# Fewer finished tiles sent to DRAM and two a group, three f32 products kept on chip, more buffers for x and s, and W2's quarters summed one group later, in an eight-core attention and feed-forward layer

## The chip, the cores and the metric

The kernel runs on the eight cores of one Trainium2 chip. Each core computes 1024 of the 8192 tokens, with its own copy of all weights in DRAM, and no core waits for another. The time is that of the slowest core, in device microseconds; of the runs of the kernel before that are shown, the median is 1699.23 us (1699.48, 1699.23 and 1687.87).

The engines of a core are TensorE (PE; its weight loads are listed as PEld), VectorE (DVE), ScalarE (ACT), GpSimd (POOL) and SyncE (SP). Each runs its instructions in order, and a wait on a semaphore holds up everything behind it on that engine. Here POOL and SP issue nearly all transfers. POOL's change f32 in DRAM into bf16 on chip, and SP's move data as they are.

## What is computed

The reference, cut to what matters (x is 4 x 2048 x 2048, W1 and W3 are 8192 x 2048, W2 is 2048 x 8192):

```
xn = layernorm(x)
s  = attention(xn, Wq, Wk, Wv, Wo, rand_matrix)      # random-feature attention
hidden = silu(xn @ W1.T) * (xn @ W3.T)               # [tokens, 8192]
hidden = fwht(hidden)                                # Walsh-Hadamard over 8192
g   = silu(hidden @ W2.T)
out = x + s * g
```

## The kernel before

**Stages.** The attention runs first and leaves s in DRAM (SD). Then come 32 *groups* of the up stage (`for g in range(NPR)`), which make the 64 tiles of `hidden` (a tile, or u tile, is 128 rows x 1024 tokens in bf16, 256 KB), two a group. Then the down stage multiplies `hidden` with W2 in seven passes P5, P3, P2, P1, P6, P7, P4 (L379) of 256 matmuls each.

**Up stage.** A group multiplies by Strassen's scheme in Winograd's form, with 7 products for two weight matrices (z = 0 and 1), each 8 matmuls of 128x512: A11B11, A12B21, S2T2, S1T1, S3T3, S4B22, A22T4 (`product`, L904). POOL loads a group's weights as four transfers of 512 KB into W (W13, `load`, L640). Six places of 2048 columns of W take them in turn, so a load waits for the product that frees its place. DVE makes differences of the weights (`weight_sum`, L1361), adds products (`output_sum`, L1368), multiplies silu by the other branch (`gate`, L1385), and PE then multiplies each half of a u tile by a 128 x 128 Hadamard matrix (`hadamard`, L898), behind the waits on `gate`.

**Butterflies.** The rest of the Walsh-Hadamard transform is additions and differences of whole u tiles (`butterfly`, L1394 and L1395), taken in the order of `windows()`, up to six a group; the 31 of REST come after the last group. The last level, tile kp with tile kp + 32, is done in the down stage (`left_difference`, `top`, L1417 to L1428).

**What is sent to DRAM.** The tiles 0 to 31 are finished by the groups 19 to 21. SP stores all 32 into UD (`spill`, L498), each pair as soon as its butterfly is done, and `homes()` gives 23 of their places to later tiles (GIVEN; `gate` waits on the stores for them). From group 30 on, 64 half tiles come back (`load_left`, L505). NU = 42 places hold u tiles.

**W2.** Four of the seven passes need sums of W2's quarters. POOL loads all four quarters of 128 rows into PB (`load_quads`, L622, 1 MB on chip, two buffers); DVE adds them in place (`quad_sums`, L1402 to L1407); SP stores the sums into TD (`keep_sums`, L492, 1 MB), from which the passes load them later. Quarter set 0 is loaded ahead of the first group, set g + 1 in group g (L705), and set g is summed in group g. A load into PB waits for the store of the set two before it, and POOL's later weight loads wait behind it.

**End of the down stage.** Three products are kept in f32 to be added to later passes: P5 in XA, then written to DRAM (XD) so that P3 can use XA; P2 in XB. The eight output groups are finished per pass: `add_kept` (L1451) adds a kept product to a pass, ACT makes silu (`gate_out`, L1170), and `finish` (L1461, L1467) multiplies by s and adds x, with 3 places for x (XR) and 4 for s (SR), each x place being refilled only when the store from it has landed (`store`, L554 to L563). PE's next pass waits in each bank for `add_kept` (`bank_free`). SP brings XD back between the stores of the outputs 8 to 15 (L575 to L580).

Of the kernel before, what the change touches and what calls it, by code (L numbers as in the profile page):

```python
# [8 lines left out]
F32 = mybir.dt.float32  # L9
# [6 lines left out]
DM = 2048  # L16
# [50 lines left out]
NU = 42  # L67
XNTF_SLOT, PB_SLOT, XS_SLOT, TS_SLOT = 0, 58, 66, 78
# [37 lines left out]
def homes(taken, rest):  # L106

    where, home, moves = {}, [], {}
    spare, idle, stored = FIRST + 32, [FIRST + 33 + i for i in range(NU - 33)], []
# [9 lines left out]
    for g in range(NPR):  # L119
        for i, j in taken[g][0]:  # L120
            butterfly(i, j)
        for a in (2 * g, 2 * g + 1):
            if a < 32:
                where[a] = FIRST + a
# [13 lines left out]
def build_program():  # L138
# [29 lines left out]
    XD = nc.dram_tensor("XD", [8, 128, 512], F32)  # L168
# [7 lines left out]
    HOME, MOVES, STORED, GIVEN, RIGHT, SPARE = homes(TAKEN, REST)  # L176
    BF_ORDER = [pair for three in TAKEN for some in three for pair in some] + REST
    FREE_U = [slot for _, slot in STORED[GIVEN:]]
    LEFT = FREE_U + list(range(0, 8)) + list(range(70, 74)) + list(range(66, 70)) + list(range(8, 12)) + list(range(74, 77))
    NFREE = len(FREE_U)  # L180
    HANDED = {NA - GIVEN + n: n // 8 for n in range(GIVEN)}
    D_SLOT, S_SLOT = 12, 77
# [17 lines left out]
    d_xr = [sem(f"d_xr{i}") for i in range(3)]  # L200
    d_sr = [sem(f"d_sr{i}") for i in range(4)]
    d_xz, d_sz = sem("d_xz"), sem("d_sz")
    d_o = [sem(f"d_o{i}") for i in range(3)]
    d_oz = sem("d_oz")
    d_pb, d_ts = [sem(f"d_pb{i}") for i in range(2)], [sem(f"d_ts{i}") for i in range(2)]
    d_lc, d_la = [sem(f"d_lc{i}") for i in range(8)], [sem(f"d_la{i}") for i in range(8)]
    d_x5s, d_x5 = sem("d_x5s"), [sem(f"d_x5{i}") for i in range(8)]
# [11 lines left out]
    d_us = [sem(f"d_us{i}") for i in range(4)]  # L219
# [13 lines left out]
    sb("DTlow", [128, D_SLOT * TOK], BF16, ectx)  # L233
    XR = [sb(f"XR{i}", [128, 512], F32, ectx) for i in range(3)]
    SR = [sb(f"SR{i}", [128, 512], BF16, ectx) for i in range(2)]
    sb("DTmid", [128, (PB_SLOT - D_SLOT - 4) * TOK], BF16, ectx)
    XA = [sb(f"XA{i}", [128, 512], F32, ectx) for i in range(8)]
    sb("DTup", [128, (S_SLOT - PB_SLOT - 8) * TOK], BF16, ectx)
    SR += [sb(f"SR{i}", [128, 512], BF16, ectx) for i in range(2, 4)]
    XB = [sb(f"XB{i}", [128, 512], F32, ectx) for i in range(8)]  # L240
    ectx.close()
    XNTF = sb("XNTF", [128, NK * TOK], BF16)
# [46 lines left out]
    sb("Uhold", [128, NU * TOK], BF16, uctx)  # L289
# [94 lines left out]
    for kp in range(32):  # L384
        TOPS.append((LEFT[kp], RIGHT[32 + kp], spare))
        spare = LEFT[kp]
    DEAD = [new for _, _, new in TOPS]
    SILB = [DT[:, DEAD[i // 2] * TOK + i % 2 * 512:DEAD[i // 2] * TOK + i % 2 * 512 + 512] for i in range(8)]

# [16 lines left out]
    def last_s(b):  # L406

        return slot_ap(TOPS[b][1], 0, 512)
# [32 lines left out]
    def sync_program(sp):  # L441
# [56 lines left out]
        def spill(n):  # L498
            tile, slot = STORED[n]
            if n % 2 == 0:  # L500
                sp.wait_ge(s_bf, 2 * BF_ORDER.index((tile, tile + 16)) + 2)
            sp.dma_start(bass.AP(UD, tile * 128 * TOK, [[TOK, 128], [1, TOK]]),
                         slot_ap(slot, 0, TOK)).then_inc(d_us[n // 8], 16)

        def load_left(kp, half):  # L505
            sem = (d_la, d_lc)[half][kp // 4]
            sp.dma_start(slot_ap(LEFT[kp], half * 512, 512),
                         bass.AP(UD, kp * 128 * TOK + half * 512, [[TOK, 128], [1, 512]])).then_inc(sem, 16)

        spilled = 0  # L510
        for g in range(NPR):
            done = [pair for three in TAKEN[:g] for some in three for pair in some] + TAKEN[g][0] + TAKEN[g][1]
            while spilled < 32 and (STORED[spilled][0], STORED[spilled][0] + 16) in done:
                spill(spilled)
                spill(spilled + 1)
                spilled += 2
            if g == NPR - 2:
                for m in range(4):
                    sp.wait_ge(d_us[m], 128)
                for kp in range(NFREE):  # L520
                    load_left(kp, 1)
            if g == NPR - 1:
                sp.wait_ge(s_pr, MADE[g, 1, A12B21])
                for kp in range(NFREE, NFREE + 8):
                    load_left(kp, 1)
            keep_sums(g)
        sp.wait_ge(s_pr, MADE[NPR - 1, 1, S1T1])
        for kp in range(17, 25):
            load_left(kp, 1)
        sp.wait_ge(s_pr, MADE[NPR - 1, 1, S3T3])  # L530
        for kp in range(25, 29):
            load_left(kp, 1)
        sp.wait_ge(s_pr, MADE[NPR - 1, 1, S4B22])
        for kp in range(29, 32):
            load_left(kp, 1)
        for kp in range(32):
            load_left(kp, 0)
        for b in range(8):
            sp.wait_ge(s_ps, b + 1)
            sp.dma_start(bass.AP(XD, b * 128 * 512, [[512, 128], [1, 512]]), XA[b][:, :]).then_inc(d_x5s, 16)  # L540

        def load_x(o):
            tt, dc = out_at(o)
            to, done = (XR[o % 3], d_xr[o % 3]) if o < 24 else (XB[o % 8], d_xz)
            sp.dma_start(to[:, :], bass.AP(XFFN, tt * 128 * DM + dc * 512, [[DM, 128], [1, 512]])
# [1080 lines left out]
```

## Time and profile before

| what | value |
|---|---|
| median of the runs | 1699.23 us |
| the profiled execution, its own time | 1700.18 us |
| its span, slowest core (0) | 1698.6 us |
| the other cores | 1663.6 to 1687.3 us |
| PE busy | 1608.7 us (95%) |
| DVE busy | 992.3 us (58%) |
| ACT, POOL busy | 475.1 us, 204.7 us |
| share of the chain that ended last | PE 78%, DMA 14%, DVE 3% |
| up stage on core 0 | 448.6 to 1283.6 us |
| down stage on core 0 | 1283.6 to 1698.6 us |

A line of the page gives engine, line, operation, out<-in and count, then busy time and mean length, then the idle time before them and what ended it. PE is busy 95% of the span. What remains is a few waits, each of which has its place in the timeline, and the attention stage, which the change does not touch.

### The profile page before, as it was taken

Reading aid. Unit: us, or ns where it says so; the run is one execution under the profiler, and the core shown is the slowest. Engines: PE = TensorE matmul, PEld = TensorE weight load, DVE = VectorE, ACT = ScalarE, POOL = GpSimd, SP = SyncE. Lnnn points to the kernel's source line nnn. Section 1 sums busy time; section 2 is a strip of 40 time slices with the busy share of each in tenths; the row PEclk is TensorE's granted clock in tenths of the full one; section 3 lists DMA queues with packets and bytes.
Section 4 is the critical chain, followed back from the end, with each engine's and each line's share of the span. In section 5 each row is a group of like instructions: output and inputs, shape, how many; then the busy total and the mean of one; then the engine's idle time right before and its main releaser. Section 6 shows DMA issues by size and latency. Waiting matters only on the chain.

```text
span 1698.6 us, 24470 instructions; the slowest of 8 cores (1663.6 to 1698.6 us)
## 1 busy us (share of the span) xinstructions
PE 1608.7 (95%) x7568; PEld 736.0 (43%) x7568; DVE 992.3 (58%) x1644; ACT 475.1 (28%) x779; POOL 204.7 (12%) x374
## 2 busy tenths in 40 slices
PE   4999998899989999999999977999999999999988
PEld 2444443444434444444444433444444444434433
DVE  4577886541255765877577756787756950342032
ACT  2666672300123333333333322333330110110011
POOL 3111110000000101101001000110101212211110
PEclk9999999899999999999999998999999999999989
DMA  9887768474799999999999999999999999969993
GB/s 224 167 164 160 180 132 135 70 127 96 127 165 170 168 178 152 176 180 160 165 173 175 197 209 190 161 178 176 167 216 291 195 167 170 165 186 255 262 273 137
DMA packets 124349, 299.00 MB, mean 176 GB/s; under 512 B 20752, under 2 KB 37904, under 8 KB 118080
## 3 DMA queue, kind: packets, MB, share of 16 engines
q0 software_dynamic: 54816, 192.44, 66.4%
q1 hardware_dynamic: 69408, 105.00, 23.4%
q8 instruction: 66, 1.08, 0.3%
q14 instruction: 59, 0.48, 0.1%
HBM read 391.13 MB, written 56.72 MB: 264 GB/s over the span
## 4 chain that ended last, share of the span: by engine, by line
PE 78%; DMA 14%; DVE 3%; issue 2%; SPq 1%; ACT 1%; POOL 0%; DVEq 0%; ACTq 0%; POOLq 0%
PE p L935 41%; PE p L957 20%; PE p L746 6%; DMA W<-W 5%; PE p L884 5%; DMA XR<-XFFN 2%; DMA BC<-RD 2%; PE p L838 2%; PE p L898 2%; DMA RD<-NM 1%; PE p L762 1%; SPq L463 1%; DMA OUT<-XR 1%; DVE BN L1189 1%; DMA W<-WKQ 1%
## 5 line engine op out<-in xcount | busy, mean ns | idle before, releaser
L935 PE MATMUL p<-XNTF,W 128*128 128x512 bf16 x2048 | 473.6, 382 | 1.6 <-DVE SNX L1368 1.6
L957 PE MATMUL p<-W,DT 128*128 128x512 bf16 x1792 | 395.7, 383 | 12.0 <-DVE XA L1451 8.0
L935 PEld LDWEIGHTS p<-XNTF,W 128*128 128x128 bf16 x2048 | 201.5, 98 | 247.3 <-issue 9.3
L957 PEld LDWEIGHTS p<-W,DT 128*128 128x128 bf16 x1792 | 176.1, 98 | 231.2 <-issue 23.7
L935 PE MATMUL p<-XS,W 128*128 128x512 bf16 x1024 | 236.7, 379 | 0.0
L746 PE MATMUL p<-XNTA,W 128*128 128x512 bf16 x768 | 177.2, 385 | 2.0 <-ACT XNTA L1035 1.4
L935 PEld LDWEIGHTS p<-XS,W 128*128 128x128 bf16 x1024 | 100.2, 98 | 120.8
L640 POOL DMA_DIRECT2D W<-W x128 | 67.6, 529 | 668.5 <-PE p L935 600.5
L1394 DVE TENSOR_TENSOR DT<-DT 128x1024 bf16<-128x1024 bf16 x160 | 110.3, 690 | 18.8 <-ACT DT L1103 9.0
L1361 DVE TENSOR_TENSOR W<-W 128x1024 bf16<-128x1024 bf16 x160 | 104.3, 684 | 25.1 <-DMA W<-W 21.1
L746 PEld LDWEIGHTS p<-XNTA,W 128*128 128x128 bf16 x768 | 75.3, 99 | 92.1 <-issue 7.6
L1395 DVE TENSOR_TENSOR DT<-DT 128x1024 bf16<-128x1024 bf16 x160 | 109.5, 684 | 0.0
L1103 ACT CAST DT<-p 128x512 bf16<-128x512 f32 x128 | 74.9, 585 | 89.2 <-PE p L898 89.2
L1116 ACT COPY p<-p 128x512 f32<-128x512 f32 x64 | 36.5, 570 | 223.0 <-PE p L935 223.0
L1385 DVE TENSOR_TENSOR DT<-SIL,p 128x512 bf16<-128x512 bf16 x64 | 43.9, 687 | 91.6 <-PE p L935 91.5
L1368 DVE TENSOR_TENSOR SNX<-SNX,p 128x512 f32<-128x512 f32 x64 | 43.9, 686 | 89.7 <-PE p L935 88.6
L884 PE MATMUL p<-W,MIXT 128*128 128x512 bf16 x384 | 83.0, 379 | 0.0
L1467 DVE TENSOR_TENSOR XR<-XR,SR 128x512 f32<-128x512 f32 x24 | 16.6, 693 | 102.6 <-DMA XR<-XFFN 101.6
L898 PE MATMUL p<-DT,H128s 128*128 128x512 bf16 x128 | 48.9, 382 | 25.8 <-DVE DT L1385 25.8
L762 PE MATMUL p<-W,XNTA 128*128 128x512 bf16 x256 | 64.3, 399 | 7.8 <-DVE VT L1254 7.8
L1437 DVE TENSOR_TENSOR DT<-DT 128x512 bf16<-128x512 bf16 x32 | 13.6, 426 | 99.5 <-PE p L957 96.5
L1333 DVE TENSOR_TENSOR STG<-p,BOB 128x512 bf16<-128x512 f32 x32 | 22.1, 691 | 75.7 <-PE p L884 65.1
(113 smaller groups left out, 1568.0 us busy)
## 6 DMA issues: line engine op xcount, KB each, us to landing
W<-W POOLq DMA_DIRECT2D x128, 512.0 KB, 9.9
PB<-W2U POOLq DMA_DIRECT2D x32, 1024.0 KB, 15.9
TD<-PB SPq DMA_DIRECT2D x32, 1024.0 KB, 19.5
W<-TD POOLq DMA_DIRECT2D x64, 512.0 KB, 8.5
W<-W2U POOLq DMA_DIRECT2D x48, 512.0 KB, 13.2
W<-WKQ POOLq DMA_DIRECT2D x24, 512.0 KB, 9.1
BC<-RD SPq DMA_DIRECT2D x48, 256.0 KB, 7.3
W<-WO POOLq DMA_DIRECT2D x16, 512.0 KB, 10.6
```

What stands on the lines that cost most here:

```text
L640: g.dma_start(wslot(n, 0, 2048), bass.AP(src, j * 128 * 2048, [[2048, 128], [1, 2048]])).then_inc(d_w[slot_of(n)], 16)
L746: ins = t.matmul(P[2 + u % 2][:, :], wslot(n, k * 128, 128), free(XNTA, c * 4 * DM + k * 128, (DM, 4), (1, 128), row=NK * TOK), start=(k = ...
L762: ins = t.matmul(P[2 + gs % 2][:, :], XNTA[:, tt * DM + k * 128:tt * DM + k * 128 + 128], wslot(n, (k % 4) * 512, 512), start=(k == 0), st ...
L884: ins = t.matmul(P[WB[r]][:, :], MIXT[:, m * 1024 + r * 128:m * 1024 + r * 128 + 128], wslot(n, (m % 4) * 512, 512), start=(m == 0), stop= ...
L898: t.matmul(P[6 + w % 2][:, :], H128[:, :], u_home(a, tc * 512, 512), start=True, stop=True).then_inc(s_h, 1)
L935: ins = t.matmul(P[b][:, :], w, x_part(p, k), start=(k == 0 and p in (A11B11, S1T1)), stop=(k == 7), skip_group_check=True)
L957: return t.matmul(P[DB[b]][:, :], stationary(r, kp, b // 2), w, start=(kp == 0 and r in (P5, P1, P2)), stop=(kp == 31), skip_group_check=True)
L1103: a.copy(u_home(2 * g + h, tc * 512, 512), P[6 + w % 2][:, :]).then_inc(s_he, 1)
L1361: v.tensor_tensor(out, one, two, op=ALU.subtract).then_inc(s_tw, 1)
L1368: v.tensor_tensor(kept, kept, P[bank(g, p, z)][:, :], op=ALU.add).then_inc(s_cc, 1)
L1394: v.tensor_tensor(slot_ap(new, 0, TOK), one, two, op=ALU.add).then_inc(s_bf, 1)
L1395: v.tensor_tensor(two, one, two, op=ALU.subtract).then_inc(s_bf, 1)
```

## The change

1. Two more places for u tiles (84 and 85), so 44 tiles stay; the places given to later tiles are 21 (GIVEN), and only those 21 of the 32 finished tiles are stored. They go two a group, from group 19 to group 29, whatever is finished earlier. The other 11 stay where they are and come first in the order of the inner dimension of the down stage (`K_ORDER`; the host permutes W2's rows alike). 42 half tiles are loaded instead of 64.
2. Quarter set g is loaded in group g and summed in group g + 1; the last set is summed behind the last gates. Nothing of W2 is loaded ahead of the first group.
3. P5 is kept in XA, P3 in XB and P2 in XC, which lies in the first halves of 16 u places that are free by then. XD and its 16 transfers are gone.
4. x has 5 places instead of 3, refilled two stores behind; s has 16 places, in u places that are free by then, filled at the end of P2. The x of the outputs 24 to 31 is loaded after output 15, not after output 7.

```
-NU = 42
+U_SLOTS = tuple(range(16, 58)) + (84, 85)
+FIRST_SPILL = 19
+NXR = 5
...
-    HANDED = {NA - GIVEN + n: n // 8 for n in range(GIVEN)}
+    STAYED = STORED[GIVEN:]
+    GONE = STORED[:GIVEN]
+    K_ORDER = [tile for tile, _ in STAYED + GONE]
+    LEFT = [slot for _, slot in STAYED] + LANDS
+    HANDED = {NA - GIVEN + n: n // 2 for n in range(GIVEN)}
...
+    KEPT = (P2, P3, P5)
+    EARLY = sorted(right for _, right, _ in TOPS[:16])
+    XC = [two_halves(EARLY[2 * b], EARLY[2 * b + 1]) for b in range(8)]
+    def kept_tile(r, b):
+        return {P5: XA, P3: XB, P2: XC}[r][b]
...
+    def s_tile(o):
+        return slot_ap(TOPS[16 + o % 16][1], 0, 512)
...
         for g in range(NPR):
-            done = [pair for three in TAKEN[:g] for some in three for pair in some] + TAKEN[g][0] + TAKEN[g][1]
-            while spilled < 32 and (STORED[spilled][0], STORED[spilled][0] + 16) in done:
-                spill(spilled)
-                spill(spilled + 1)
-                spilled += 2
-            if g == NPR - 2:
-                for m in range(4):
-                    sp.wait_ge(d_us[m], 128)
-                for kp in range(NFREE):
-                    load_left(kp, 1)
...
-            keep_sums(g)
+            for n in (2 * (g - FIRST_SPILL), 2 * (g - FIRST_SPILL) + 1):
+                if 0 <= n < GIVEN:
+                    spill(n)
+            if g > 0:
+                keep_sums(g - 1)
...
+        load_left(31, 1)
+        keep_sums(NPREP - 1)
+        for j in range(NSTAY, 32):
+            load_left(j, 0)
-        for b in range(8):
-            sp.wait_ge(s_ps, b + 1)
-            sp.dma_start(bass.AP(XD, b * 128 * 512, [[512, 128], [1, 512]]), XA[b][:, :]).then_inc(d_x5s, 16)
...
-            if 1 <= o < 22:
-                sp.wait_ge(d_o[(o - 1) % 3], 16 * ((o - 1) // 3 + 1))
-                load_x(o + 2)
-            if o + 4 < 24:
-                load_s(o + 4)
+            if o >= 2 and o - 2 + NXR < 24:
+                sp.wait_ge(d_o[(o - 2) % NXR], 16 * ((o - 2) // NXR + 1))
+                load_x(o - 2 + NXR)
+            if o < 16:
+                load_s(o + 16)
-        sp.wait_ge(s_dn, 16)
-        for o in range(3):
+        sp.wait_ge(s_dn, 8 * (P3 + 1))
+        for o in range(NXR):
             load_x(o)
-        for o in range(4):
+        sp.wait_ge(s_dn, 8 * (P2 + 1))
+        for o in range(16):
             load_s(o)
-        for o in range(8):
+        for o in range(16):
             store(o)
         for last in range(24, 32):
             load_x(last)
-            load_s(last)
-        for b in range(8):
-            sp.wait_ge(s_gl, 8 + b + 1)
...
-            sp.dma_start(XA[b][:, :], bass.AP(XD, b * 128 * 512, [[512, 128], [1, 512]])).then_inc(d_x5[b], 16)
-            store(8 + b)
...
-        load_quads(0)
...
-            if h == 0 and z == 1 and pair + 1 < NPREP:
-                load_quads(pair + 1)
+            if h == 0 and z == 1 and pair < NPREP:
+                load_quads(pair)
...
             for i, j in TAKEN[g][1]:
                 butterfly(i, j)
-            quad_sums(g)
+            if g > 0:
+                quad_sums(g - 1)
...
         gate(NPR - 1, 1, 0)
+        quad_sums(NPREP - 1)
         for i, j in REST:
```

On SP, these are the rows from the last stores of W2's sums (TD) ahead of the finished tiles to the tiles' return, in the kernel before (UD is where finished tiles go; DT<-UD brings them back; xN is a row N times):

```order
36 L494 DMA TD<-PB 128x4x1024 x19
37 L502 DMA UD<-DT 128x1024 x10
38 L494 DMA TD<-PB 128x4x1024
39 L502 DMA UD<-DT 128x1024 x12
40 L494 DMA TD<-PB 128x4x1024
41 L502 DMA UD<-DT 128x1024 x10
42 L494 DMA TD<-PB 128x4x1024 x9
43 L507 DMA DT<-UD 128x512 x9
```

The same place on SP in the change, from the first stored tiles on:

```order
36 L513 DMA TD<-PB 128x4x1024 x18
37 L521 DMA UD<-DT 128x1024 x2
38 L513 DMA TD<-PB 128x4x1024
39 L521 DMA UD<-DT 128x1024 x2
40 L513 DMA TD<-PB 128x4x1024
41 L521 DMA UD<-DT 128x1024 x2
```

Where ten, twelve and ten tiles stood together between two stores of sums, two stand now, and eleven times (the last time one).

On POOL, these are the transfers around the first group in the kernel before (W<-W are the weights of the up stage, PB<-W2U a quarter set):

```order
74 L640 DMA W<-W 128x2048 x6
75 L625 DMA PB<-W2U 128x4096
76 L640 DMA W<-W 128x2048 x2
77 L625 DMA PB<-W2U 128x4096
78 L640 DMA W<-W 128x2048 x4
```

And in the change:

```order
74 L643 DMA W<-W 128x2048 x8
75 L628 DMA PB<-W2U 128x4096
76 L643 DMA W<-W 128x2048 x4
77 L628 DMA PB<-W2U 128x4096
78 L643 DMA W<-W 128x2048 x4
```

The seventh and eighth weight transfer now stand ahead of every quarter set.

On SP again, these are the rows around the store of output 8 in the kernel before, the first of pass P6's outputs (OUT<-XR); XB<-XFFN and DT<-SD bring x and s of the last eight outputs, XA<-XD a kept product, XR and SR x and s of a later output:

```order
86 L545 DMA XB<-XFFN 128x512
87 L551 DMA DT<-SD 128x512
88 L545 DMA XB<-XFFN 128x512
89 L551 DMA DT<-SD 128x512
90 L579 DMA XA<-XD 128x512
91 L557 DMA OUT<-XR 128x512
92 L545 DMA XR<-XFFN 128x512
93 L551 DMA SR<-SD 128x512
```

And in the change the rows from the store of output 15 on, the last of that pass:

```order
107 L566 DMA OUT<-XR 128x512
108 L555 DMA XR<-XFFN 128x512
109 L560 DMA DT<-SD 128x512
110 L555 DMA XB<-XFFN 128x512 x8
111 L566 DMA OUT<-XR 128x512
112 L555 DMA XR<-XFFN 128x512
```

The eight transfers of x for the last outputs have moved from ahead of output 8 to behind output 15, and nothing comes from XD any more.

## Rows read from the trace of the kernel before

**Rows 1.** Spans and granted clocks of the cores, two of eight.

```profile
core 0: 1698.6 us, clock 0.980
core 1: 1680.1 us, clock 0.987
```

**Rows 2.** Waits of PE on core 0 from 440 us: total us, times, longest.

```profile
PE p L898 <- DVE DT L1385: 25.8, 5, 10.2
PE p L957 <- DVE XA L1451: 8.0, 2, 5.5
PE p L957 <- DVE XB L1451: 3.9, 2, 3.6
```

**Rows 3.** Timeline of PE: first S2T2 product of groups 0, 3 and 4.

```profile
455.52 1.89 PE L935 MATMUL p<-XS,T2z 128*128 128x512 bf16 x8
...
541.18 1.89 PE L935 MATMUL p<-XS,T2z 128*128 128x512 bf16 x8
566.22 1.89 PE L935 MATMUL p<-XS,T2z 128*128 128x512 bf16 x8
```

**Rows 4.** Timeline of POOL in group 0: start, length, what, idle before.

```profile
457.96 0.53 POOL L625 DMA_DIRECT2D PB<-W2U  x1 [7.60 <-DMA SD<-STG]
458.52 1.08 POOL L640 DMA_DIRECT2D W<-W  x2
```

**Rows 5.** Timeline of DVE in group 0, quarter sums and the next group's weights.

```profile
467.92 0.69 DVE L1402 TENSOR_TENSOR PB<-PB 128x1024 bf16<-128x1024 bf16 x1 [11.44 <-DMA PB<-W2U]
...
475.18 0.69 DVE L1361 TENSOR_TENSOR W<-W 128x1024 bf16<-128x1024 bf16 x1 [2.91 <-DMA W<-W]
```

**Rows 6.** Timeline of PE: S2T2 of groups 21 and 23, a wait between.

```profile
991.84 1.89 PE L935 MATMUL p<-XS,T2z 128*128 128x512 bf16 x8
...
1017.92 0.58 PE L898 MATMUL p<-DT,H128s 128*128 128x512 bf16 x1 [10.16 <-DVE DT L1385]
...
1065.60 1.89 PE L935 MATMUL p<-XS,T2z 128*128 128x512 bf16 x8
```

**Rows 7.** Timeline of POOL: the quarter set loaded last before the second wait.

```profile
1021.18 0.53 POOL L625 DMA_DIRECT2D PB<-W2U  x1 [25.77 <-DMA TD<-PB]
```

**Rows 8.** Line 494: landing of the TD store issued at 980.3 (group 20).

```profile
DMA to landing us min/median/max: 40.3/40.3/40.3
```

**Rows 9.** Line 640: landing of weight pairs issued at 915.5, 965.6 and 990.7.

```profile
DMA to landing us min/median/max: 6.6/7.4/8.3
...
DMA to landing us min/median/max: 11.1/11.6/12.2
...
DMA to landing us min/median/max: 20.5/20.6/20.7
```

**Rows 10.** DMA queues of 857:882, then 982:1020: packets, MB, share of 16 engines.

```profile
q0 software_dynamic: 713, 3.14, 82.5%
q1 hardware_dynamic: 464, 0.92, 10.0%
...
q0 software_dynamic: 720, 3.15, 56.4%
q1 hardware_dynamic: 2323, 4.32, 48.3%
```

**Rows 11.** Timeline of PE on core 1, group 20: its wait there.

```profile
977.83 0.38 PE L898 MATMUL p<-DT,H128s 128*128 128x512 bf16 x1 [2.31 <-DVE DT L1385]
```

**Rows 12.** Timeline of PE: passes P6 and P7, then P4, first matmuls left out.

```profile
1509.43 114.33 PE L957 MATMUL p<-W,DT 128*128 128x512 bf16 x511 [0.22 <-DVE XB L1451]
...
1635.92 55.48 PE L957 MATMUL p<-W,DT 128*128 128x512 bf16 x249 [2.46 <-DVE XA L1451]
```

**Rows 13.** Timeline of DVE between P7 and P4: outputs 10 and 23.

```profile
1597.51 0.69 DVE L1467 TENSOR_TENSOR XR<-XR,SR 128x512 f32<-128x512 f32 x1 [25.41 <-DMA XR<-XFFN]
...
1635.08 0.69 DVE L1451 TENSOR_TENSOR XA<-XA,p 128x512 f32<-128x512 f32 x1 [2.36 <-DMA XA<-XD]
```

**Rows 14.** Timeline of DVE: first butterfly of REST, first difference for P3.

```profile
1290.21 0.69 DVE L1394 TENSOR_TENSOR DT<-DT 128x1024 bf16<-128x1024 bf16 x1 [5.60 <-ACT DT L1103]
...
1333.37 0.42 DVE L1417 TENSOR_TENSOR DT<-DT 128x512 bf16<-128x512 bf16 x1
```

**Rows 15.** A stretch of P4's start: length, PE busy, granted clock, DMA share, GB/s.

```profile
1630.00:1636.00 6.00, 3.48 (x7) 0.50 0.90 246
```

More of the change, by code:

```diff
@@ L108, in homes @@
     where, home, moves = {}, [], {}
-    spare, idle, stored = FIRST + 32, [FIRST + 33 + i for i in range(NU - 33)], []
+    spare, idle, stored = U_SLOTS[32], list(U_SLOTS[33:]), []
     def butterfly(i, j):
@@ L123, in homes @@
             if a < 32:
-                where[a] = FIRST + a
+                where[a] = U_SLOTS[a]
             elif idle:
@@ L218, in build_program @@
     s_silu, s_gate = sem("s_silu"), sem("s_gate")
-    d_us = [sem(f"d_us{i}") for i in range(4)]
+    d_us = [sem(f"d_us{i}") for i in range((GIVEN + 1) // 2)]
     s_pt, s_tp = sem("s_pt"), sem("s_tp")
@@ L232, in build_program @@
     ectx = contextlib.ExitStack()
[L233 to L236, printed above, removed]
+    DF = sb("DF", [128, NSLOT * 512], F32, ectx)
+    ectx.close()
+    ectx = contextlib.ExitStack()
+    sb("DTa", [128, 12 * TOK], BF16, ectx)
+    XR = [sb(f"XR{i}", [128, 512], F32, ectx) for i in range(4)]
+    sb("DTb", [128, 42 * TOK], BF16, ectx)
     XA = [sb(f"XA{i}", [128, 512], F32, ectx) for i in range(8)]
-    sb("DTup", [128, (S_SLOT - PB_SLOT - 8) * TOK], BF16, ectx)
-    SR += [sb(f"SR{i}", [128, 512], BF16, ectx) for i in range(2, 4)]
+    sb("DTc", [128, 9 * TOK], BF16, ectx)
+    XR += [sb("XR4", [128, 512], F32, ectx)]
     XB = [sb(f"XB{i}", [128, 512], F32, ectx) for i in range(8)]
     ectx.close()
+    XR, XA, XB = ([tile[:, :] for tile in some] for some in (XR, XA, XB))
     XNTF = sb("XNTF", [128, NK * TOK], BF16)
@@ L502, in spill @@
             sp.dma_start(bass.AP(UD, tile * 128 * TOK, [[TOK, 128], [1, TOK]]),
[L503 to L510, printed above, removed]
[L511 to L526 removed]
+                         slot_ap(slot, 0, TOK)).then_inc(d_us[n // 2], 16)
@@ new lines, in load_left @@
+        def load_left(j, half):
+            sem = (d_la, d_lc)[half][j // 4]
+            sp.dma_start(slot_ap(LEFT[j], half * 512, 512),
+                         bass.AP(UD, K_ORDER[j] * 128 * TOK + half * 512, [[TOK, 128], [1, 512]])).then_inc(sem, 16)
+        for g in range(NPR):
+            for n in (2 * (g - FIRST_SPILL), 2 * (g - FIRST_SPILL) + 1):
[3 more added lines that the diff above has]
+                keep_sums(g - 1)
+        for m in range(len(d_us)):
+            sp.wait_ge(d_us[m], 16 * min(2, GIVEN - 2 * m))
@@ L527, in sync_program @@
+        sp.wait_ge(s_pr, MADE[NPR - 1, 1, A12B21])
+        for j in range(NSTAY, NSTAY + 8):
+            load_left(j, 1)
         sp.wait_ge(s_pr, MADE[NPR - 1, 1, S1T1])
-        for kp in range(17, 25):
-            load_left(kp, 1)
+        for j in range(NSTAY + 8, NSTAY + 16):
+            load_left(j, 1)
         sp.wait_ge(s_pr, MADE[NPR - 1, 1, S3T3])
-        for kp in range(25, 29):
-            load_left(kp, 1)
+        for j in range(NSTAY + 16, NSTAY + 20):
+            load_left(j, 1)
@@ L963, in ready @@
             if r == P5:
-                if kp % 4 == 0:
-                    t.wait_ge(d_lc[kp // 4], 64)
+                if kp >= NSTAY and (kp == NSTAY or kp % 4 == 0):
+                    t.wait_ge(d_lc[kp // 4], 16 * len(range(max(NSTAY, kp // 4 * 4), kp // 4 * 4 + 4)))
+                if kp == 0:
+                    t.wait_ge(s_bf, 2 * FIRST_DONE)
             elif r == P3:
@@ L1531, in build_program, with k_order @@
     return nc
+def k_order():
+    _, _, stored, given, _, _ = homes(*windows())
+    return [tile for tile, _ in stored[given:] + stored[:given]]
 def own_rows(core):
```

107 lines of the change are left out of this document (46 added, 61 removed).

## The prediction

> **What bounds the kernel now.** The spans of the cores come first: the time is core 0's, 1698.6 us of span, and 1.6 us lie around it (1700.18 us). That execution is 0.95 us above the median of the runs shown, so a change of its span carries over to the median as it is. The next core is 18.5 us shorter [rows 1], so core 0 is read, and the others must be looked at once core 0 has become shorter.
>
> The list of what PE waited for comes next, since PE is busy 95% of the span. In the up and down stages it waits for DVE alone: 25.8 us for `gate` ahead of the Hadamard matmuls, 8.0 us for `add_kept` with XA and 3.9 us with XB [rows 2]. A wait's own length is less than what it costs, because PE runs slowly after it; so the cost is read from PE's timeline as the distance of equal places. Regular groups are 25.04 us apart, from 541.18 to 566.22 [rows 3], and a group has 116 matmuls (14 products of 8, 4 Hadamard ones), 0.2159 us each. Three stretches are longer than that.
>
> Start of the up stage: three groups take 541.18 - 455.52 = 85.66 us instead of 75.12 [rows 3]: **10.5 us lost**. Two quarter sets stand at the head of POOL's queue, and the weight pair for group 1 is issued between them [rows 4]. DVE has to sum a set in group 0, waits 11.44 us for it until 467.92, and begins its second weight difference only at 475.18, after a further wait for the weights [rows 5].
>
> Groups 21 and 22: two groups take 1065.60 - 991.84 = 73.76 us instead of 50.08: **23.7 us lost** [rows 6]. DVE's gate is late there because weights are late, and the weights are late because of SP. Ten to twelve finished tiles stand ahead of a store of sums on SP's queue. That store landed 40.3 us after its issue [rows 8], the next quarter set waits for it and held POOL for 25.77 us [rows 7], and the weights behind it are issued late and all together. A pair takes 6.6 to 8.3 us to land in a regular group, 11.1 to 12.2 in group 20, about 20.6 in group 21 [rows 9].
>
> From P7 to P4: P6 and P7 end at 1509.43 + 114.33 = 1623.76, and P4 at 1635.92 + 55.48 = 1691.40 [rows 12]. A pass is 256 x 0.2159 = 55.3 us, so P4 could end at 1679.0: **12.4 us lost**, of which 8.0 is the wait and the rest DVE's pace and a clock of 0.50, the lower level of 1.2 GHz, which was granted after PE had stood idle [rows 15]. DVE is late since output 10 waited 25.41 us for its x, with every later output behind it, and since the last product comes back from XD late [rows 13].
>
> **The change, part by part.**
>
> *Quarter sets one group later.* The second weight pair of group 1 now stands first. Issued at about 458 and landed in 6.6 to 8.3 us as in a regular group [rows 9], it is there at 466 to 467, not 475. PE comes to the Hadamard matmul 15.9 us after S2T2 (1017.92 - 10.16 - 991.84 [rows 6]), in group 0 at 471.4. Between lie two differences, a sum and the gate, four DVE instructions of 0.69 us, 2.8 us in all. The wait is gone, and so is that for the sums. The weights of group 2 still run beside a quarter set, so I leave 1 us: gain **9.5** (bounds 0 and 10.5).
>
> *Stores two a group.* The block of ten and twelve tiles is gone, and a store of sums has at most 0.5 MB beside it. The 23.7 us go entirely; what the spread costs stands apart. SP's queue moves 4.32 MB in 48.3% of 38 us, 4.25 us a MB, while crowded, and POOL's 3.15 MB in 56.4%, 6.8 us a MB; a regular group has 82.5% and 10.0% of 25 us, 23.1 us of 25 [rows 10]. The 0.5 MB add 2.1 us: 25.2 us of work in a group of 25.04, just full. The lower bound is nothing: in group 20, with its twelve tiles, weights landed after 11.1 to 12.2 us [rows 9] and PE of core 0 did not wait. The upper bound is core 1's 2.31 us at the same place [rows 11], in all of the 10.5 groups: 24 us. I take **4** as a loss, nearer to the lower end, as two tiles are a sixth of what group 20 carried. No gain below nothing is to be had here, since a group without waits is PE's own work.
>
> *Given places and places 84, 85.* A gate waits for the store of its pair, issued two groups or more, 50 us, ahead; even the 40.3 us of [rows 8] would fit. Nothing. The 22 half-tile loads that go away lie beside full PE: nothing, neither gain nor loss.
>
> *Last sums behind the last gates.* Four DVE instructions of 0.69 us, 2.8 us, come in ahead of REST, where DVE stood idle for 5.60 us [rows 14]. Behind them REST and the differences for P3 are queued. P3 begins at 1283.6 + 55.3 = 1338.9, and its first difference at 1333.37 [rows 14]; so even without that idle time 5.5 us of cover remain. Should the last quarter set land more than some 5 us too late, each further us is one of PE. I take nothing. On SP, the return of the first halves stands behind the last store of sums; P3's differences need them about 60 us later.
>
> *Three kept products, more places.* Transfers of 2 MB to XD and 2 MB back go. x of the outputs 8 to 10 is issued behind the stores 5 to 7, in P6, 40 us ahead of its use; x of 11 and 12 waits for stores that landed long before, and only 13 to 15 form a chain of store, landing and load. The eight x of the last outputs, which ran into that chain before, come behind output 15. So the 12.4 us go: gain **12.4** (bounds 0 and 12.4). P2's copy into two halves and `add_kept` from them move as many elements as before: nothing, up to one DVE instruction of 0.69 us at the start of P6. The wait of 3.9 us ahead of P6 stays; its cause is in P1's last differences, which are untouched. Behind P4 nothing changes: 1698.6 - 1691.4 = 7.2 us.
>
> **The sum.** 1698.6 - 9.5 - 23.7 - 12.4 + 4 = 1657.0 us of span, and with 1.6 around it 1658.6, **1659 us**. Core 1 would have to gain under 23.1 us to be the slowest then; it, too, has the waits of the groups 20 to 22, so I expect it close below.
>
> **Rivals.**
>
> *The spread stores cost weights in every group.* For it: DMA is already at 23.1 of 25 us, and core 1 waited in the group with twelve tiles and no blocked POOL. It gives 24 us instead of 4: 1679 us. Against it: PE of core 0 took that group without a wait. The Trainium skill, "DMA: Bandwidth & Descriptors", section "Queues, rings and completion order", says that a DMA engine goes round the queues that have work, packet by packet. By that rule a store on SP's queue takes turns with the weights in whichever group it runs, and eleven groups are disturbed where three were: this rival's 1679. The trace agrees that weights land later beside stores, 11.1 to 12.2 us against 6.6 to 8.3. Chance 0.16.
>
> *The wait ahead of P4 stays.* The chain of stores and loads for the outputs 13 to 15 takes longer than P7, or the last eight x now collide with P4. For it: one load of x took over 25 us [rows 13]. Against it: that one ran into sixteen others, now gone from there. 1659 + 12.4 = 1671 us, chance 0.08.
>
> *The start gains nothing*, as the weights of group 1 are late for another reason (POOL waited 7.60 us for the stores of s before all of this [rows 4]). 1659 + 9.5 = 1668 us, chance 0.06.
>
> *Slower: POOL is held in eleven groups.* Stores of tiles sit between the stores of sums; if these land so late that the quarter set holds POOL as at 1021.18, then each of eleven groups loses 11.8 us (half of 23.7): 1655 + 130 = 1785 us. By proportion of 25.77 us held to 11.8 lost, it is slower than before from about 8 us held in each group on. Against it: 0.5 MB is 2.1 us of the queue, not ten tiles. Chance 0.03.
>
> *Several of the first three together*, 1682 to 1699: chance 0.05.
>
> **How the numbers follow.** The forecast has 0.62. Within 1% (17 us, about what a measurement of this kernel can tell from no change) means 1682 to 1716. Faster by more: the forecast, the wait ahead of P4, the start, and 0.10 of the spread stores, 0.86 together. Within: 0.06 of the spread stores and 0.05 for several, 0.11. Slower: 0.03. The range goes up to 1680, the rival of the spread stores. Downward, no cost of the stores and the whole of the start give 1653.6, and the runs of before reach 11.4 us under their median; I take 1645.
>
> **What would show it.** Right: S2T2 25.04 us apart from group 1 on and through the groups 19 to 31; no wait of PE longer than 1 us ahead of a Hadamard matmul; a quarter set that holds POOL for a few us at most; P4 ending 55 us after P7; no XA in PE's waits. The spread stores show as weight pairs that land after 12 us in the groups 19 to 29 and short waits for `gate` in most of them. The prediction is wrong if PE's loss in those groups exceeds 20 us, if DVE still waits for x between P7 and P4, or if another core, with a later start of the up stage, ends after core 0.

## The result, and the profile after

The change takes 1670.83 us, against 1699.36 us for the kernel before (medians of all executions): a ratio of 0.9852, with a 95% interval of 0.9818 to 0.9885. The profiled execution took 1672.06 us. In a later series the change took 1653.4 us against 1683.39 us, 0.9828 [0.9792, 0.9864]. The experiments below ran in three series on two chips; the chip of this first series is not on record. Since both kernels are some 16 us faster in the later series, experiments are compared by ratios within one series, and by the stretches of their profiles. Ratios and losses leave out executions, and in one profile below two cores, whose die ran at a lower clock.

The spans after, to hold against [rows 1]:

```profile
core 0: 1661.4 us, clock 0.992
core 1: 1652.7 us, clock 0.993
...
core 3: 1670.5 us, clock 0.991
```

The slowest core is now core 3, not core 0. What PE waited for there from 440 us on (total, times, longest), to hold against [rows 2]:

```profile
PE p L900 <- DVE DT L1388: 10.4, 5, 3.5
PE p L959 <- DMA W<-W2U: 6.9, 7, 1.4
PE p L959 <- DVE DF L1451: 4.1, 3, 3.6
```

The wait for XA is gone. The one that stood at XB [rows 2] is there with 3.6 us as before (P2 is kept in XC now, which the profile calls DF). The wait for `gate` has shrunk and not vanished. A new one has come: W2's own weights, 6.9 us in seven pieces.

**Start of the up stage.** PE, POOL and DVE of core 0, as in [rows 3], [rows 4] and [rows 5]; first PE's S2T2 in the groups 0 and 3:

```profile
443.65 1.89 PE L937 MATMUL p<-XS,T2z 128*128 128x512 bf16 x8
...
518.76 1.89 PE L937 MATMUL p<-XS,T2z 128*128 128x512 bf16 x8
```

Three groups take 75.11 us, which is three times 25.04: nothing is lost. POOL issues the weight pair ahead of the only quarter set:

```profile
445.62 1.08 POOL L643 DMA_DIRECT2D W<-W  x2 [7.11 <-PE p L937]
446.69 0.54 POOL L628 DMA_DIRECT2D PB<-W2U  x1
```

DVE waits 1.83 us for the weights, ends the gate early enough, and adds the first quarters at 470.84, in group 1, without a wait:

```profile
455.68 0.69 DVE L1364 TENSOR_TENSOR W<-W 128x1024 bf16<-128x1024 bf16 x1 [1.83 <-DMA W<-W]
...
470.84 0.69 DVE L1405 TENSOR_TENSOR PB<-PB 128x1024 bf16<-128x1024 bf16 x1
```

**Groups 19 to 29.** The distances of S2T2 from group 18 to 31, less 13 x 25.035 us, are what is lost there: 18.6, 15.3, 20.9, 14.3, 17.4, 17.9, 16.4 and 13.1 us on the cores 0 to 7, in the mean 16.7. In the kernel before it was 23.4 in the mean, and 23.7 on core 0. On core 3, group 21 takes 30.02 us:

```profile
976.48 1.89 PE L937 MATMUL p<-XS,T2z 128*128 128x512 bf16 x8
...
995.91 0.58 PE L900 MATMUL p<-DT,H128s 128*128 128x512 bf16 x1 [3.52 <-DVE DT L1388]
...
1006.50 1.89 PE L937 MATMUL p<-XS,T2z 128*128 128x512 bf16 x8
```

POOL is held there ahead of the quarter sets, as at [rows 7] but in small portions that grow to a stall and then start again:

```profile
930.69 0.53 POOL L628 DMA_DIRECT2D PB<-W2U  x1 [3.27 <-DMA TD<-PB]
...
958.79 0.53 POOL L628 DMA_DIRECT2D PB<-W2U  x1 [6.05 <-DMA TD<-PB]
...
986.48 0.53 POOL L628 DMA_DIRECT2D PB<-W2U  x1 [8.86 <-issue]
...
1008.21 0.53 POOL L628 DMA_DIRECT2D PB<-W2U  x1 [0.69 <-DMA TD<-PB]
```

Two stretches of seven groups each on core 3, without tiles and with them (length, busy time of PE, PEld, DVE, ACT and POOL, granted clock, DMA share, GB/s):

```profile
707.00:882.00 175.00, 175.00 (x813) 79.32 (x812) 121.53 (x193) 56.36 (x99) 18.46 (x35) 1.00 0.96 168
957.00:1132.00 175.00, 166.72 (x757) 74.48 (x756) 128.23 (x207) 52.10 (x91) 17.42 (x33) 0.98 1.03 176
```

The share of the DMA engines is at its limit in the second. The transfers of the same two stretches, first without tiles, then with (count, KB each, median us to landing):

```profile
W<-W POOLq DMA_DIRECT2D x28, 512.0 KB, 8.9
TD<-PB SPq DMA_DIRECT2D x7, 1024.0 KB, 18.4
...
W<-W POOLq DMA_DIRECT2D x26, 512.0 KB, 14.3
TD<-PB SPq DMA_DIRECT2D x7, 1024.0 KB, 25.9
```

**Down stage.** PE of core 3 in P5 and P3 (and what of P2 follows without a gap), in P2 and P1, and from P6 to the end of P4:

```profile
1264.45 129.66 PE L959 MATMUL p<-W,DT 128*128 128x512 bf16 x600
1394.52 24.49 PE L959 MATMUL p<-W,DT 128*128 128x512 bf16 x112 [0.41 <-DMA W<-W2U]
1420.36 34.69 PE L959 MATMUL p<-W,DT 128*128 128x512 bf16 x160 [1.34 <-DMA W<-W2U]
...
1492.34 0.38 PE L959 MATMUL p<-W,DT 128*128 128x512 bf16 x1 [3.64 <-DVE DF L1451]
...
1493.53 169.28 PE L959 MATMUL p<-W,DT 128*128 128x512 bf16 x766 [0.22 <-DVE DF L1451]
```

P6, P7 and P4 run in one row without a gap, 766 matmuls. In [rows 12] 12.2 us lay between the end of P7's row and the start of P4's, with two waits and only P4's first seven matmuls in them. The gaps are ahead of it now. SP issues two bursts, which were not in P2 and P1 in this form before:

```profile
1370.02 3.57 SPq L555 DMA_DIRECT2D XR<-XFFN  x5
1427.50 19.32 SPq L560 DMA_DIRECT2D DT<-SD  x16
```

W2's weights that were issued at 1342.86, 1391.20 and 1448.69 (ahead of the bursts, behind the first, behind the second) land so:

```profile
DMA to landing us min/median/max: 14.1/14.1/14.1
...
DMA to landing us min/median/max: 22.3/22.3/22.3
...
DMA to landing us min/median/max: 27.9/27.9/27.9
```

The eight places of W give a lead of eight loads of 3.45 us, 27.6 us. At 27.9 it is used up. POOL also issued two of these loads some 4.5 us behind that pace, at 1371.45 and 1427.54, which takes as much from the lead; the kernel before has such gaps as well. Two of the seven waits, 0.41 and 1.34 us, came before s was issued at 1427.50. Core 5 took the same two bursts and never waited: its loads landed in 9.2 to 10.7 us ahead of them and in 20.0 at most behind. So the bursts add 10 to 14 us to a landing on both cores, and whether PE waits hangs on where the landings stood before; why core 3's were longer is open. The down stage, from the last S2T2 to the end, takes 429.4 us on core 3, against 419.8 on core 5, which had no such wait.

### The profile page after: what moved, and what is told of

It reads as the page before. It is cut to its first block, busy times and chain, and to the rows that moved or that the text cites. A ratio compares the mean times of both kernels' runs of the same rounds, so it can differ in the third digit from the quotient of the medians.

```text
span 1670.5 us, 24397 instructions; the slowest of 8 cores (1649.4 to 1670.5 us)
## 1 busy us (share of the span) xinstructions
PE 1602.1 (96%) x7568; PEld 734.2 (44%) x7568; DVE 991.4 (59%) x1644; ACT 475.5 (28%) x779; POOL 204.8 (12%) x374
## 3 DMA queue, kind: packets, MB, share of 16 engines
q8 instruction: 66, 1.08, 0.3%
## 4 chain that ended last, share of the span: by engine, by line
PE 77%; DMA 14%; DVE 4%; issue 2%; SPq 1%; ACT 1%; POOL 0%; DVEq 0%; POOLq 0%; ACTq 0%
PE p L937 42%; PE p L959 19%; PE p L886 5%; PE p L748 5%; DMA W<-W 4%; DMA W<-W2U 4%; DMA BC<-RD 3%; PE p L840 2%; PE p L900 2%; DMA RD<-NM 1%; PE p L764 1%; SPq L482 1%; DVE BN L1192 1%; DVE NM L1248 1%; DMA W<-WKQ 1%
## 5 line engine op out<-in xcount | busy, mean ns | idle before, releaser
L959 PE MATMUL p<-W,DT 128*128 128x512 bf16 x1792 | 392.8, 381 | 11.1 <-DMA W<-W2U 6.9
L1463 DVE TENSOR_TENSOR XR<-XR,DT 128x512 f32<-128x512 f32 x24 | 16.6, 693 | 80.3 <-DMA XR<-XFFN 78.4
L1135 ACT ACTIVATE SIL<-SNY 128x512 bf16<-128x512 f32 x32 | 20.2, 630 | 147.7 <-DVE SNY L1371 147.7
## 6 DMA issues: line engine op xcount, KB each, us to landing
W<-TD POOLq DMA_DIRECT2D x64, 512.0 KB, 10.5
```

What stands on the lines that cost most here:

```text
L959: return t.matmul(P[DB[b]][:, :], stationary(r, kp, b // 2), w, start=(kp == 0 and r in (P5, P1, P2)), stop=(kp == 31), skip_group_check=True)
```

## The experiments

All are variants of the changed kernel. "Loss of the groups 19 to 29" is always the excess from S2T2 of group 18 to 31, as above.

**The change itself, again, in a later series.** No edit.

> The change itself, unaltered, beside the three others on one chip. The change's first profile lost 13 to 21 us in the groups 19 to 29 and up to 6.9 us on W2U weights in P2 and P1; kernels like it on another chip lost 4 to 10 us and, where s came late, nothing on W2U. Theory (both losses belong to the change): no loss in the groups 0 to 3, some loss in the groups 19 to 29 on every core (4 to 21 us), W2U waits of 1 to 7 us on several cores; 1655 to 1670 us. Rival (they belong to that one execution): under 4 us in the groups 19 to 29, no W2U waits; about 1648 us.

Measured: 0.9828 [0.9792, 0.9864]. Nothing is lost in the groups 0 to 3 on any core, as in the first profile. Loss of the groups 19 to 29: 4.4 to 10.6 us, mean 8.2. W2U waits on three cores, 0.6, 1.2 and 4.7 us. Both losses belong to the change, as expected. Their size depends on the chip or the execution: 8.2 here, 16.7 in the first profile.

**No tile is stored.** The kernel leaves out the stores and the waits on them, and what is loaded back comes from the tensor of s in the same sizes, so its output is not the reference's.

```
-            for n in (2 * (g - FIRST_SPILL), 2 * (g - FIRST_SPILL) + 1):
-                if 0 <= n < GIVEN:
-                    spill(n)
```

> The change without any store of finished tiles; what is loaded back comes from another tensor in DRAM (s) with the same sizes, so the output is not the reference's. Theory of bytes: the groups 19 to 31 are 25.04 us apart throughout and the loss of 14 to 21 us is gone, 1652 to 1657 us. If the loss came from the moved quarter sets and not from the stores, it stays, and the time stays at 1671.

Measured: 0.9748 [0.9718, 0.9777]. The groups 19 to 29 lose 0.0 us on all eight cores. Core 7 in the stretch of the seven groups:

```profile
957.00:1132.00 175.00, 175.00 (x813) 79.36 (x811) 139.79 (x222) 56.62 (x98) 18.47 (x35) 1.00 0.98 168
```

Without the stores the whole loss is gone. DMA is nearly full without them.

**Every second tile is stored**, 11 tiles, one a group. The places of the other ten are filled from the tensor of s, so this output, too, is not the reference's.

```
-                if 0 <= n < GIVEN:
+                if 0 <= n < GIVEN and n % 2 == 0:
```

> The change with every second of the 21 tiles left out of the stores (11 are stored, one a group; the others' places are filled on return from the tensor of s, so the output is not the reference's). Theory of bytes with a fixed price: half the loss, 7 to 10 us in the groups 19 to 31. If DMA has some room in a group and only what is over it costs, less than 4 us.

Measured: 0.9778 [0.974, 0.9816]. The loss is 0.0 or 0.1 us on seven cores and 1.7 on one. The same row on core 7:

```profile
957.00:1132.00 175.00, 175.00 (x813) 79.36 (x811) 140.52 (x225) 56.61 (x98) 18.46 (x35) 1.00 1.02 177
```

So half of the tiles cost next to nothing and the whole of them 7 to 17 us (7.1 and 7.4 in two kernels on this experiment's own chip, below): no fixed price a MB, but a room that is used up. The DMA share doesn't tell how much room is left. On core 7 it was 0.98 without tiles, and seven tiles more, 1.8 MB, still went through in the same 175 us. Seven groups without tiles move 168 GB/s x 175 us = 29.4 MB, and fourteen tiles of 0.262 MB make it 33.1. Core 3 of the change moved 176 GB/s, by which 33.1 MB take 188 us, and its groups of that stretch lost 5.0 + 1.9 + 5.0 = 11.9 us. These figures agree because they are one: the rate is that of the lengthened stretch. It doesn't show that 176 is the most that could have gone through.

**Three tiles a group**, in seven groups instead of eleven.

```
-            for n in (2 * (g - FIRST_SPILL), 2 * (g - FIRST_SPILL) + 1):
+            for n in range(3 * (g - FIRST_SPILL), 3 * (g - FIRST_SPILL) + 3):
```

> Three tiles stored a group instead of two, in seven groups (19 to 25) instead of eleven: the same 21 tiles, 5.25 MB. Theory (a group has room for some stores, about 0.4 MB, and what is above it is lost): 0.75 - 0.4 = 0.35 MB too much in seven groups, 2.45 MB, against 0.1 x 10.5 = 1.05 MB for two: the loss of the groups 19 to 29 is about double the change's on this chip. Rival 1 (a fixed price a MB): the same loss as the change, in fewer groups. Rival 2 (each group with stores pays once for its disturbance): seven elevenths of the change's loss.

Measured: 0.9863 [0.9814, 0.9911], a loss of 6.6 to 14.9 us, mean 10.5, against 8.2 for the change in the same series. That is 1.28 times, not double and not seven elevenths: nearest to the first rival, whose fixed price the half stores exclude. So a room of 0.4 MB that each group has for itself doesn't fit. A room that several groups share would fit both experiments; it was not tried by itself.

**The tiles as soon as they are finished**, as the kernel before did it, but 21 of them.

```
-            for n in (2 * (g - FIRST_SPILL), 2 * (g - FIRST_SPILL) + 1):
-                if 0 <= n < GIVEN:
-                    spill(n)
+            done = [pair for three in TAKEN[:g] for some in three for pair in some] + TAKEN[g][0] + TAKEN[g][1]
+            while spilled < GIVEN and (STORED[spilled][0] - STORED[spilled][0] // 16 * 16, STORED[spilled][0] % 16 + 16) in done:
+                spill(spilled)
+                spilled += 1
```

> The change, with its 21 finished tiles stored as soon as they are finished (in the groups 19 to 21) and not two a group. Theory of bytes: what PE loses in the groups 19 to 31 is a price per MB stored, about 3 us (23.7 us for 8 MB before, 14 to 21 us for 5.25 MB in the change), whatever the pace; the groups 19 to 31 then lose 14 to 21 us here as well, but in two groups instead of five or six, and the time stays within 4 us of 1671. Theory of pace: a block holds POOL, the spread does not; then the loss is 23 us or more, and the time 1678 to 1685.

Measured: 0.9885 [0.9817, 0.9954]. On six cores the loss is 10.7 to 11.4 us, mean 11.0, nearly all in group 21; neither theory expected so little. PE and POOL of core 2:

```profile
991.35 0.59 PE L902 MATMUL p<-DT,H128s 128*128 128x512 bf16 x1 [7.46 <-DVE DT L1390]
```

```profile
993.14 0.53 POOL L630 DMA_DIRECT2D PB<-W2U  x1 [24.02 <-issue]
```

The block is back, and POOL is held for 24.02 us, nearly as long as at [rows 7]. But it costs 11.0 us. Kernels on this experiment's own chip that spread the same 21 tiles over eleven groups (s behind P1, and three x places, below) lost 7.4 and 7.1 in the mean, so the spreading is worth some 4 us there. What it is worth to have 21 tiles in the block and not 32 is not shown. The 32 cost 23.4 us, but in the first series, where the change, too, lost twice as much as later (16.7 against 8.2); by that proportion, an estimate, 32 tiles would have cost some 11.5 us here.

**A tile store waits for the store of sums ahead of it to land**, so that it can't delay POOL's next quarter set.

```
+            if g >= FIRST_SPILL and 2 * (g - FIRST_SPILL) < GIVEN:
+                sp.wait_ge(d_ts[g % 2], 16 * (g // 2))
```

> The change, with each pair of stored tiles issued only when the store of the sums before it has landed. If PE's loss in the groups 19 to 31 comes from POOL being held by late stores of sums (held 3 to 9.6 us a group on core 3), POOL is held no longer than in regular groups, weights are issued on time, and the loss falls from 14 to 21 us to under 6; 1657 to 1663 us. If it is bytes, the stores run beside the weight pair that is needed soonest instead, and the loss stays at 12 us or more; 1667 to 1675 us.

Measured: 0.9826 [0.9788, 0.9863], a loss of 1.3 to 23.9 us, mean 11.6. The loss stays. But POOL was held no less: the longest hold ahead of a quarter set is 7.8 to 16.4 us on the eight cores, against 7.8 to 11.5 in the two kernels named above, and a store of sums still took up to 31.9 us to land. The edit did not bring about what it was meant to, so whether the loss comes through POOL being held, or through weights that land later, stays open.

**Part 2 undone:** set 0 is loaded ahead of the first group, set g + 1 in group g, and set g is summed in group g.

```
+        load_quads(0)
...
-                load_quads(pair)
+                load_quads(pair + 1)
...
-                quad_sums(g - 1)
+            quad_sums(g)
...
-                keep_sums(g - 1)
+            keep_sums(g)
```

> The change with its second part undone: set 0 of W2's quarters is loaded ahead of the first group again, set g + 1 in group g, and summed in group g + 1's own place as before. If the start's 10.5 us came from the two sets ahead of the weights, the first three groups take 83 to 86 us again instead of 75.1 (S2T2 of group 0 to group 3), PE waits for gate in group 0, and the time is 8 to 11 us above the change's 1670.8. If the weights of group 1 were late for another reason, the first three groups stay near 75 us and the time near 1671 us.

Measured: 0.9828 [0.9798, 0.9858]. The groups 0 to 3 lose 3.2 to 9.0 us, mean 5.9 (in the kernel before 7.1). DVE of core 0 waits for the quarter set again, as in [rows 5]:

```profile
459.13 0.69 DVE L1404 TENSOR_TENSOR PB<-PB 128x1024 bf16<-128x1024 bf16 x1 [10.52 <-DMA PB<-W2U]
```

So the gain at the start is part 2's. But the groups 19 to 29 lose only 1.1 to 6.3 us here, mean 3.6, and the ratio is that of the change in its later series: the 8 to 11 us by which the time was expected to rise did not come.

**Part 2 undone, and s loaded behind P1.** The edit above, and that of the next experiment.

> Part 2 undone (set 0 ahead of the first group, each set summed in the group after its load as before) and the 16 s loads behind P1 instead of P2. Theory (the later sums gain only the start, and cost nothing in the groups 19 to 29; s late takes the W2U waits away): 3 to 9 us lost in the groups 0 to 3, in the groups 19 to 29 as much as the change on this chip, no W2U wait; within 5 us of the change, since 3 to 9 us come back and up to 7 us go. Rival (the later sums crowd the groups 19 to 29): its loss there is under half of the change's, and it is 5 to 10 us faster than the change.

Measured: 0.986 [0.983, 0.989]. The start loses 4.3 to 8.9 us, mean 6.4, the groups 19 to 29 0.8 to 7.6, mean 3.8, under half of the change's 8.2 in the same series; the rival of the crowding has its sign, though not its time. No W2U wait. Core 0 in the seven groups:

```profile
957.00:1132.00 175.00, 174.50 (x809) 78.97 (x808) 137.43 (x222) 55.94 (x98) 18.46 (x35) 1.00 1.03 185
```

Core 0 moved 185 GB/s here and lost 1.4 us; the change's core 0 moved 180 in that series, and lost 8.7. The rate is again that of a stretch that had to wait less, and why it had to is open. In group 18 of core 0, both kernels issue the same transfers at the same distance from S2T2 (0.49, 1.01, 13.01 and 23.80 us on POOL).

**s behind P1 instead of P2.**

```
-        sp.wait_ge(s_dn, 8 * (P2 + 1))
+        sp.wait_ge(s_dn, 8 * (P1 + 1))
         for o in range(16):
             load_s(o)
```

> The change, with the first 16 tiles of s loaded after pass P1 instead of after P2. If PE's new waits for W2's weights in P2 and P1 (6.9 us on core 3, 4.9 on core 2, 4.1 on core 4) come from these 2 MB beside transfers that are at their limit, those in P1 go, the slowest core gains 4 to 7 us and the time is 1664 to 1668 us; the ends of the outputs 0 to 7 come later without being waited for. If the lead of the weights was lost earlier (the tiles' return, x after P3), the waits stay and the time is 1671.

Measured: 0.9807 [0.9757, 0.9856]. No W2U wait on any core, and a down stage of 419.5 to 422.1 us; PE waits for nothing new. Whether the time falls by the 4 to 7 us expected is not shown, as the change itself was not run in that series. The groups 19 to 29 lose 7.4 us in the mean.

**Three x places instead of five**, each refilled one store behind.

```
-NXR = 5
+NXR = 3
```

> The change, with 3 places for x, refilled one store behind as before, instead of 5. If three places made the outputs late, DVE waits for x between P7 and P4 until after P7's end, PE waits ahead of P4 for XA 3 to 9 us, and the time is 5 to 12 us above the change's. If not, there is no wait and the time is 1671.

Measured: 0.9796 [0.9746, 0.9846], a loss of the groups 19 to 29 of 7.1 us in the mean. No wait ahead of P4 on any core, and no W2U wait. So the number of x places is not what freed the way to P4; what is left for that is the XD trip, the eight x loads, which moved, and the places for s, sixteen instead of four.

**Three x places and s behind P1.** Both edits.

> Candidate: the change with the 16 s loads behind P1 and three x places instead of five (so three x transfers and no s transfer run beside P2 and P1). Theory (s and the burst of x crowd W2's weights): no W2U wait on any core, the down stage 419 to 421 us on all cores, 3 to 8 us faster than the change on this chip. Rival (W2U weights are late through something else, or DVE then waits for s in P6): the waits stay or new ones of 3 us and more for s stand ahead of P7, and the time is that of the change within 2 us.

Measured: 0.9844 [0.9806, 0.9882], no W2U wait, a down stage of 419.5 to 421.5 us (419.5 to 425.1 for the change in the same series, the longest on the core that waited 4.7 us for W2U). The waits go, but the 3 to 8 us expected don't show in the ratio: the down stage is 0.8 us shorter in the mean over the cores and 3.6 on the worst one, and the interval is wider than that.

**The XD trip put back**: XA is written to XD behind P5 and comes back between the stores of the outputs 8 to 15.

```
+            sp.dma_start(bass.AP(XD, ...), XA[b]).then_inc(d_x5s, 16)
...
+            sp.dma_start(XA[b], bass.AP(XD, ...)).then_inc(d_x5[b], 16)
+            store(8 + b)
```

> The change, with the trip of the kept product P5 to DRAM and back put in again (8 stores after P5, 8 loads between the stores of the outputs 8 to 15, and add_kept waiting for them); the values are the same. If this trip made the wait ahead of P4, PE waits there for XA again, 5 to 9 us, and the time is 8 to 13 us above the change's. If it was the three places for x or the x of the last outputs, no wait appears and the time is 1671 to 1674.

Measured: one execution, 1657.37 us, so no interval and no verdict on the time. PE's waits on core 0:

```profile
PE p L970 <- DVE DF L1465: 4.3, 4, 3.6
PE p L970 <- DMA W<-W2U: 2.7, 2, 2.5
PE p L970 <- DVE XA L1465: 2.4, 1, 2.4
```

XA is waited for again on three cores (2.4, 1.8 and 0.4 us; in the kernel before on five, 1.1 to 9.5, and 8.0 on core 0), less than the 5 to 9 us expected, and W2U on all eight (0.6 to 6.5 us). So XD alone is a part of the lost 12.4 us, not all of it; neither the eight x of the last outputs, which stay behind output 15 here, nor the places for s were tried alone. The kernel before had that trip and no wait for W2U, so the trip alone doesn't make one; with the bursts of x and s it has the most.

Over all profiles with five x places and s behind P2, 28 of 72 cores have a W2U wait (8 of them with the XD trip); with s behind P1, none of 24. That the two bursts lengthen the landings is shown by the rows of core 3 and core 5. That s is needed for most of the waits is made likely by the none of 24. It is not shown more firmly, as kernels that are equal in P2 and P1 had W2U waits on none of eight cores in two profiles and on six in another; and the kernel with three x places and s behind P2 had none either.

No version is shown to beat the change: the best ratios, 0.9796 and 0.9807, have intervals that overlap with its 0.9828.

## Why the prediction was right or wrong

The forecast of 1659 us was 12 us too low, inside its range of 1645 to 1680. Its terms, for core 0 and for the core that turned out the slowest:

| term (us) | predicted, core 0 | after, core 0 | after, core 3 |
|---|---|---|---|
| S2T2 of group 0 | 455.5 | 443.65 | 450.71 |
| 31 groups of 25.035 | 776.1 | 776.1 | 776.1 |
| lost in the groups 0 to 3 | 1 | 0.0 | 0.0 |
| lost in the groups 3 to 31 | 4 | 19.3 | 14.3 |
| last S2T2 to the end | 420.3 | 422.4 | 429.4 |
| span | 1657 | 1661.4 | 1670.5 |

*Quarter sets one group later.* Right: all of the start came back, and with part 2 undone it went again. The whole 10.5 us were to be had on core 0, as no wait remained for the 1 us that was kept back. What the prediction did not see is that the loss in the groups 19 to 29 is about 4 us larger with this part than without it, so that its net worth is some 2 us, an estimate from the means of the cores in the later series (6.4 gained, 8.2 - 3.8 lost).

*Stores two a group.* The block that was to go did go, and what it did has shrunk: the longest landing of a store of sums in the groups 18 to 31 is 30.7 us on any core (40.3 in [rows 8]), the longest hold of POOL ahead of a quarter set 14.0 us, on core 5 (25.77 in [rows 7]). Two things were wrong. All of the 23.7 us were put down to the block and its order, and nothing to the number of tiles, which matters for stores that are spread: 11 of them cost next to nothing, 21 cost 7 us on the same chip. And the term for the spread stores was mis-sized: it was taken as 4, and measured as 14 to 19 in the table, 8.2 in the mean of the cores in the later series. The prediction had worked out 25.2 us of work in a group of 25.04 from [rows 10], "just full", and then chose a value near nothing because core 0 had once passed a crowded group without a wait. The rows fit a lead of the weights on which one such group can live and which eleven in a row use up: on core 3 the first loss falls in group 21, the third with tiles. The upper bound, 24 us, held. This is the rival of the spread stores, between its price and the forecast's. The Trainium skill, "DMA: Bandwidth & Descriptors", section "Queues, rings and completion order", says that an engine goes round the queues with work packet by packet. The trace agrees in so far as weights land in 14.3 us beside tiles and in 8.9 without; the taking of turns itself is not seen in these rows.

*The given places, fewer half-tile loads, the last sums behind the last gates.* Right: PE of core 3 runs 600 matmuls in a row, 129.66 us, from the end of the up stage through P5 and P3.

*Three kept products, more places.* The 12.4 us came back: P6, P7 and P4 have no gap. The reason was partly wrong. x of the outputs 11 and 12 was said to wait only for stores that landed long before. On SP, x of 11 stands behind the store of output 8, and DVE of core 3 waits for five x after all, but ends before P7's first product:

```profile
1564.35 0.69 DVE L1463 TENSOR_TENSOR XR<-XR,DT 128x512 f32<-128x512 f32 x1 [7.25 <-DMA XR<-XFFN]
...
1594.79 0.69 DVE L1463 TENSOR_TENSOR XR<-XR,DT 128x512 f32<-128x512 f32 x1 [3.64 <-DMA XR<-XFFN]
1601.69 0.69 DVE L1451 TENSOR_TENSOR XA<-XA,p 128x512 f32<-128x512 f32 x1 [6.21 <-PE p L959]
```

The prediction named a wait for x between P7 and P4 as a sign that it is wrong. These waits stand within P7, where output 10's stood in [rows 13], and they have no price, as 6.21 us of cover are left.

*The loading of x and s, costed at nothing.* Wrong, and the prediction named no cover for it. Five x of 0.262 MB and 16 s of 0.131 MB, 3.4 MB, come beside P2 and P1, whose weights keep DMA full (a share of 1.05 to 1.08 on core 3 from 1340 to 1480 us in the kernel before, too). At the 171 GB/s that moved there, 3.4 MB are 20 us, an estimate; a landing of 14.1 us grew to 27.9, above the lead of 27.6. Core 3 waited 6.9 us, and its down stage is 9.6 us longer than core 5's.

*The slowest core.* The prediction summed core 0 and said that the others must be looked at. Core 0 began its up stage 11.9 us earlier than in the execution before, for no reason that the change gives; that hid most of the mis-sized term there, and was luck. Core 3 began later and had the W2U waits. The wait ahead of P6, 3.6 us, stayed as said.

So the time fell into the range because the range reached up to a rival, not because the whole sum was right. Of the signs that the prediction had named for being wrong, two came: another core ended last after a later start, and on one core, by a little, the loss in those groups exceeded 20 us (20.9 on core 2). The third, DVE waiting for x, came within P7 and cost nothing.

## What to carry to other kernels

Before transfers are spread over a stretch or moved into another, read the DMA share and the landings of the stretch that is to take them, hold the landings against the lead of what is loaded there, and take a share near 1 as a warning and not as a measure: at 0.96 to 0.98 half of the tiles went in for next to nothing, and the whole of them did not. When a queue stalls behind a block of transfers, ask which of them can be left out and how the rest can be spread; on one chip halving the spread tiles was worth 7 us and spreading them 4. A row that shows one crowded group without a wait says how long the lead lasts, not what each of eleven groups costs.

## What was not expected of the hardware

With a DMA share of 1.02 or 1.03 in every case, seven groups moved 176 GB/s (the change), 177 (half the tiles) and 185 (part 2 undone), so a share at its limit stands for different rates. With part 2 undone the loss is 4 and not 8 us, although in group 18 of core 0 the issues stand at the same places. The same attention stage, with the same program, ends up to 11.1 us apart on the cores of one execution (439.6 to 450.7 us). And a PE that had waited for DVE ahead of P6 was granted the lower clock again for some microseconds, here on core 3, at nearly full PE:

```profile
1494.00:1500.00 6.00, 5.94 (x14) 1.77 (x14) 5.48 (x11) 1.89 (x3) 0.00 (x0) 0.50 0.14 46
```
